# A graph layer's gather: how far it may run ahead, and where its row numbers are kept

## The edit

The count that a batch of gathers waits for goes from "all but the last three batches before it are used" to "all but the last eight", which is the ring's whole length. `idxb` gets two halves, used in turn by blocks; ScalarE's copy of row numbers into a half waits for the gathers of the block two back instead of those of the block before.

```diff
-    AHEAD = 3
+    AHEAD = NBT
...
-        idxb = sb("idxb", [P, TB], I32)
+        idxb = sb("idxb", [P, 2 * TB], I32)
...
                     pool.wait_ge(s["idx_ready"], NBT * b + q + 1)
                     wait(pool, s["batch_used"], NBT * b + q - AHEAD + 1)
...
-                            in_offset=bass.IndirectOffsetOnAxis(ap=idxb[:, k:k + 1], axis=0))\
+                            in_offset=bass.IndirectOffsetOnAxis(ap=idxb[:, u * TB + k:u * TB + k + 1], axis=0))\
...
-            def indices(b, q):
+            def indices(b, q, u):
...
-                if not is_int(b, 0):
-                    act.wait_ge(s[f"gathered{q}"], batch_gathers(b - 1, q))
-                nc.scalar.activation(idxb[:, ks[0]:ks[-1] + 1], idx[:, bass.ds(b * TB + ks[0], len(ks))], ACT.Copy)\
+                if not (isinstance(b, int) and b < 2):
+                    act.wait_ge(s[f"gathered{q}"], batch_gathers(b - 2, q))
+                nc.scalar.activation(idxb[:, u * TB + ks[0]:u * TB + ks[-1] + 1], idx[:, bass.ds(b * TB + ks[0], len(ks))], ACT.Copy)\
                     .then_inc(s["idx_ready"], 1)
```

More of the change, by code:

```diff
@@ L498, in general_dve @@
                 dve.wait_ge(s["g_index"], 4 * i + 5)
-            V.tensor_copy(idxb[:, :], idx[:, 0:TB]).then_inc(s["g_replaced"], 1)
+            V.tensor_copy(idxb[:, 0:TB], idx[:, 0:TB]).then_inc(s["g_replaced"], 1)
             dve.wait_ge(s["g_replaced"], 1)
@@ L738, in lists @@
                     for n in range(NBT):
-                        indices(0, n)
+                        indices(0, n, 0)
             act.dma_start(wk_s[:, :, :], wk.rearrange("(c p) n -> p c n", p=P)).then_inc(s["wk_loaded"], 16)
@@ L814, in stage3 @@
                     for q in range(2 if more else 0):
-                        indices(b + 1, q)
+                        indices(b + 1, q, 1 - u)
                     block_xnT(b)
```

## What the kernel has to compute

```python
xn = _layernorm(x, axis=-1)
msgs = xn[src]                                                  # one row for each edge
summed = segment_sum(msgs, dst, num_segments=N)
counts = segment_sum(ones(E), dst, num_segments=N)
agg = summed / maximum(counts, 1.0)[:, None]
x = x + relu(agg @ W_l.T + b_l + xn @ W_r.T) + xn + linear_attention(xn)
x = x + moe_ffn(_layernorm(x))
```

## Baseline

| what | value |
|---|---|
| time, median of 3 (lowest to highest) | 3405.91 us (3401.28 to 3406.57) |
| the profiled execution's own time | 3409.7 us |
| its span | 3408.2 us |
| busy: TensorE, VectorE, ScalarE, GpSimd | 76%, 51%, 23%, 61% |
| first to last gather begins | 265.57 to 2758.93 us |
| mean granted TensorE clock | 0.796 |

### Profiler output for the unedited kernel

The page is one execution under the profiler, slowest core; times in us unless marked ns, Lnnn a source line. Parts: engine busy times, 40 slices in busy tenths (PEclk is TensorE's granted clock), DMA queues, the critical chain, the costliest instruction groups (busy, mean ns, idle before and its releaser), DMA issues.

```text
span 3408.2 us, 38315 instructions
## 1 busy us (share of the span) xinstructions
PE 2574.8 (76%) x11532; PEld 1626.5 (48%) x11532; DVE 1722.8 (51%) x3502; ACT 782.1 (23%) x1810; POOL 2063.0 (61%) x1831
## 2 busy tenths in 40 slices
PE   7886776677677777777777667676677769999997
PEld 5663343343343343343343333333343348888886
DVE  7883444444444444444444444444444446666666
ACT  4551111111111111111111111111111115555554
POOL 5446666666666666666666666666666624444444
PEclk9996777777776776776777776776777769999999
DMA  4333333333333333333333333333333331212211
GB/s 139 99 101 91 109 100 100 108 100 100 108 100 100 107 101 100 107 100 101 106 100 101 107 102 102 104 103 100 105 102 101 106 100 39 74 62 67 72 57 58
DMA packets 192238, 327.01 MB, mean 96 GB/s; under 512 B 32703, under 2 KB 138216, under 8 KB 192200
## 3 DMA queue, kind: packets, MB, share of 16 engines
q0 software_dynamic: 80160, 219.14, 21.9%
q1 hardware_dynamic: 111624, 107.01, 9.9%
q10 hardware_dynamic: 416, 0.39, 0.1%
HBM read 275.21 MB, written 51.20 MB: 96 GB/s over the span
## 4 chain that ended last, share of the span: by engine, by line
issue 25%; another core or an unknown queue 23%; POOL 17%; PE 12%; DVE 12%; DMA 5%; ACT 3%; POOLq 1%; DVEq 0%; ACTq 0%; SPq 0%
POOL ring L643 10%; PE pa L1076 3%; DMA ring<-xn_table,idxb 2%; PE pd L1042 2%; POOL work L657 2%; POOL work L672 2%; POOL work L655 2%; PE pd L1015 2%; DVE ohh L1334 2%; DMA work<-x_rows 1%; DVE bst L1184 1%; PE pc L1093 1%; DMA out<-work 1%; DVE work L1396 1%
## 5 line engine op out<-in xcount | busy, mean ns | idle before, releaser
L643 POOL DMA_INDIRECT ring<-xn_table,idxb x1661 | 1677.7, 1010 | 822.0 <-issue 773.7
L1076 PE MATMUL pa<-ring,ohh 128*128 128x512 f16 x1661 | 815.5, 491 | 476.4 <-DMA ring<-xn_table,idxb 386.6
L1354 DVE TENSOR_REDUCE ring<-pa 128x256 f32<-128x512 f32 x196 | 135.5, 691 | 1089.4 <-remote 828.6
L1076 PEld LDWEIGHTS pa<-ring,ohh 128*128 128x128 f16 x1661 | 175.9, 106 | 622.1 <-issue 452.0
L1093 PEld LDWEIGHTS pc<-ohh,ones_h 128*1 128x1 f16 x2045 | 133.7, 80 | 586.2 <-issue 586.2
L1093 PE MATMUL pc<-ohh,ones_h 128*1 128x128 f16 (+1 forms) x2045 | 395.4, 227 | 0.0
L1136 PE MATMUL pd<-parts 128*128 128x256 f32 (+1 forms) x1568 | 315.3, 284 | 30.6 <-DVE parts L1524 30.6
L1136 PEld LDWEIGHTS pd<-parts 128*128 128x128 f32 (+1 forms) x1568 | 254.1, 188 | 48.2 <-DVE parts L1524 41.2
L1334 DVE TENSOR_TENSOR ohh<-iota_f,edges 128x512 f16<-128x512 f32 (+1 forms) x391 | 272.0, 717 | 0.9 <-issue 0.9
L990 PE MATMUL pd<-work,mats 128*128 128x256 f32 x392 | 146.0, 538 | 157.0 <-ACT work L769 157.0
L769 ACT ACTIVATE work<-pd 128x512 f32<-128x512 f32 (+1 forms) x49 | 29.2, 596 | 883.5 <-remote 779.5
(11 more groups left out here) (188 smaller groups left out, 3634.7 us busy)
## 6 DMA issues: line engine op xcount, KB each, us to landing
ring<-xn_table,idxb POOLq DMA_INDIRECT x1661
yT<-in_x SPq DMA_DIRECT2D x24, 512.0 KB, 4.0
xn_table<-ring SPq DMA_DIRECT2D x24, 512.0 KB, 4.8
work<-in_x SPq DMA_DIRECT2D x48, 256.0 KB
x_rows<-work SPq DMA_DIRECT2D x48, 256.0 KB
y_rows<-work SPq DMA_DIRECT2D x48, 256.0 KB
work<-y_rows SPq DMA_DIRECT2D x24, 512.0 KB, 4.1
work<-x_rows SPq DMA_DIRECT2D x24, 512.0 KB, 3.6
```

The lines of the kernel that those rows point to most:

```text
L643: pool.indirect_dma_start(out=msgs[:, k, :, :].rearrange("p s d -> p (s d)"), out_offset=None, in_=xn_table[:, :], in_offset=bass.Indirect ...
L1076: ins = mm(pa[:, t % 2, :], oh[:, slot, :], msgs[:, k, :, :].rearrange("p s d -> p (s d)"), start=begins, stop=ends, skip_group_check=True)
L1354: V.tensor_reduce(strips[:, (NS * u + t + 1) % KEPT, :], pa[:, t % 2, :].rearrange("p (s d) -> p d s", s=PARTS), AX.X, ALU.add)\
```

## A guess before measuring

It took GpSimd and TensorE to limit each other in the gather stage, leaving GpSimd's own pace after the change: 3406 us less 324 of holes plus 40 of waits, about 3122; predicted 3125 us, 3065 to 3270 in 8 of 10 cases.

## On the chip

Slower: a run takes 16.4% more time than it did.

| | before | after |
|---|---|---|
| time, median of 8 runs | 3406.24 us (3401.28 to 3411.53) | 3963.72 us (3953.82 to 3981.39) |
| ratio to before, 95% interval | | 1.164 (1.1614 to 1.1665) |
| span of the profiled execution | 3408.2 us | 3955.4 us |
| first to last gather begins | 265.57 to 2760.18 us | 264.18 to 3292.92 us |
| one block, mean of blocks 10 to 44 | 51.1 us | 62.6 us |

The change made the kernel 16.4% slower. (The table ahead of the prediction has 2758.93 us for the last gather of before; that is the last but one.) Of the 547 us by which the span grew, 534 us lie between the first and the last gather: 3028.7 us instead of 2494.6.

A forecast was written before the change was run, and what follows sets the result against it.

The forecast's parts named there:

- the holes in GpSimd's gathers: Two pauses of about 3 us a block at batch boundaries in the gather stage, taken for GpSimd's wait on TensorE's count.
- TensorE's dense work comes in lumps: In the gather stage, said to make GpSimd and TensorE wait for each other when the lead is only three batches.
- 324 us of holes: GpSimd's idle time before gathers beyond ordinary gaps, 822.0 us less 498 us; the change was to remove it.
- some 40 us for TensorE's waits for ScalarE and VectorE: Waits around the dense work, expected to take back some 40 us of the gain.
- a gather's row numbers are written long before: Claim at the batch boundaries that row numbers are ready early, leaving the wait on TensorE's count to explain the holes.
- GpSimd's pace of 1.31 us a gather: What is left in the gather stage: 34 gathers of 1.31 us, about 44.5 us a block, if TensorE follows.
- The way to slower that was set down: Gathers meeting VectorE and other transfers take 1.25 us, not 1.01: 399 us lost, 3480 us; slower by over 0.2% given 0.06.

## Looking back

### Why the prediction was wrong

The main cause of the measured outcome: with the long lead GpSimd issues 26 gathers, 33 us, without a break, and in such a run TensorE's signals reach the other engines late. The signal of the count row (the edges of each node, which TensorE sums and ScalarE copies) came 26.2 us after the recorded end of its matmul (median of the blocks), where it was 2.9 us before. TensorE then stands 23 us a block waiting for ScalarE's copy of that row (1135.6 us in all, at most 16.5 before), and GpSimd, whose row numbers ScalarE copies behind it, waits 829.6 us in turn. That the runs do it is shown by adding waits: with two breaks a block in GpSimd's gathers the kernel took 1.080 times the time of before on the same chip (3650 us), with four 1.033 (3514 us), against 1.164 without (3964 us), and with four the count row's signal came 0.01 us after that end (median). That the copies' place behind the count row has a part in the large loss is shown by moving them ahead of it and nothing else: 1.0125 times the time of before, 3421 us. This also shortened the runs, to mostly 13 to 21 gathers, and the count row's lateness to 9.4 us, so the two parts are not priced one by one.

- **That the holes in GpSimd's gathers were the wait for TensorE's batch count: right.** With the lead of eight batches they were gone from where they stood, and the waits that came instead are mostly put down to the row-number copies (829.6 us).
- **That the count was late because TensorE's dense work comes in lumps: wrong, and not asked.** One hole ends at 1096.63 us in the kernel before, but the tile whose count it waits for is on TensorE at 1087.99, and the small matmul that gives the count ends at 1088.79 by the record. That difference was in the trace; the count's semaphore was raised only at 1095.85 us, 2.4 us after GpSimd had stopped at 1093.42. It is the rule there: in 74 of the 76 holes of over 1 us between 700 and 2400 us the matmul whose count GpSimd waits for had by the record ended before GpSimd stopped.
- **That the change removes 324 us of holes and adds nothing, with some 40 us for TensorE's waits for ScalarE and VectorE: the step that failed.** The holes were the breaks in which signals got through: in the kernel before, 203 of 276 signals that were over 0.5 us late came 2 to 3.5 us after the last gather of a run. Put back as pure added waits, two a block, they brought the changed kernel from 1.164 to 1.080 of before. What the change added was some 1119 us of TensorE's waiting for the count row alone, where the sum had 40 us, against 468 us of its waiting for gathers that went.
- **That a gather's row numbers are written long before: wrong once the gathers run ahead.** I took that from the old spacing. With the lead of eight they became GpSimd's largest wait, 829.6 us, because the copies stand in ScalarE's order behind the count row and the dense work.
- **That GpSimd's pace of 1.31 us a gather would then set the block, 44.5 us: not reached.** With the long lead the nearest was 50.7 us a block with the copies moved ahead, where signals were still held (9.4 us for the count row) and GpSimd's holes ended with TensorE's batch count again. So the lead of eight batches did not remove that wait for good.
- **The way to slower that was set down, gathers of 1.25 us through more contention: wrong.** A gather took 963 ns instead of 1010; the time went up, but not in this way.

The page "Perfetto Trace Analysis" of the Trainium skill, section "Tensor Engine Instruction (MATMUL, LD_WEIGHTS)", says that a matmul's recorded end is an estimate from its size, and that the semaphore is raised later, once PSUM has acknowledged the writes. This case agrees: of 254 signals given outside a run of gathers all came within 0.015 us of that end, but of 93 given more than 8 us into a run every one came later, by 6.3 to 26.7 us. So these records can't tell whether the matmuls or only their signals were late.

### What to carry to other kernels

A hole in a producer's timeline isn't a cost until it is known what happens in it: look at when the signal that ends it was due by the record of the engine that gives it, and ask why it came later. Where long runs of GpSimd gathers go beside TensorE work whose signals others wait for, compare matmul ends with the starts of their consumers before letting the gathers run further ahead; adding a short wait can be the faster form (here 1.033 times the time of before with four waits a block, 1.164 without), though it did not win back what the kernel took before. A lead for one engine is worth only as much as its other inputs allow: whatever that engine needs from an in-order queue (here row numbers behind a count row) has to be moved ahead as well.

### What the runs showed of the hardware that was not expected

TensorE's signals and GpSimd's gathers: in the kernel after the two cases are cleanly apart, none of 143 signals late in the first 8 us of an unbroken run and all of 93 late beyond that, by 6.3 to 26.7 us. It isn't as clean elsewhere: in the kernel before, 31 of 157 signals of the first 8 us were over 0.5 us late (at most 2.4 us), while 98 of 343 given later in a run were on time, some of them 20 us into it; and with the lead changed alone 14 of 211 outside a run were late. So the time since a run began does not alone decide. In the kernel before, late signals came mostly 2 to 3.5 us after the last gather of a run had ended. In the runs of 26 gathers one signal a run came out earlier: the last tile of the block before, recorded as ended at 1020.9 us, was signalled at 1029.71, in mid-run. VectorE's and ScalarE's signals kept to their recorded ends in both kernels (0.01 us). Why a run does this no run here shows.
